# Attention and item ranking on eight cores: first block and key weights loaded as one array in half-lane pairs, second block split ahead of the queries' copy

**Profiler page.** How to read it: one execution, slowest core, us unless ns; L and a number is a source line. 1 busy time by engine, 2 the same in 40 slices (tenths; PEclk the granted TensorE clock), 3 DMA queues, 4 the chain that set the end, 5 groups by cost and what they waited for, 6 DMA issues and landing times.

```text
span 403.9 us, 5833 instructions; the slowest of 8 cores (398.6 to 403.9 us)
## 1 busy us (share of the span) xinstructions
PE 382.5 (95%) x1739; PEld 274.1 (68%) x1739; DVE 281.4 (70%) x1056; ACT 246.7 (61%) x692; POOL 90.5 (22%) x107
## 2 busy tenths in 40 slices
PE   5979999999999999999999999999999999999970
PEld 3968888688686888687686888686786885333330
DVE  1337788768868689868787688967898987422232
ACT  2257777767677677758667678667566675122232
POOL 4065312120322022211141131321333310100000
PEclk9698999999999999999999999999999999999995
DMA  7990384685437844485418845236525789999908
GB/s 197 351 347 32 109 257 157 209 248 202 156 124 246 273 183 173 170 311 183 159 77 313 267 163 196 99 123 234 181 74 206 275 289 315 337 341 343 322 1 317
DMA packets 18640, 86.46 MB, mean 214 GB/s; under 512 B 5648, under 2 KB 6576, under 8 KB 9392
## 3 DMA queue, kind: packets, MB, share of 16 engines
q1 hardware_dynamic: 15216, 81.19, 58.4%
q0 software_dynamic: 2384, 3.23, 2.9%
q10 hardware_dynamic: 1008, 1.66, 1.4%
HBM read 81.26 MB, written 4.81 MB: 213 GB/s over the span
## 4 chain that ended last, share of the span: by engine, by line
PE 84%; DVE 8%; ACT 3%; DMA 2%; issue 1%; ACTq 0%; DVEq 0%
PE k_ps L847 61%; PE logit_ps L891 20%; DVE x L692 3%; DMA ue_raw<-ue_l 2%; PE score_ps L874 1%; DVE weighted L676 1%; ACT k_ps L546 1%; PE logit_ps L901 1%; DVE x_lo_other L640 1%; ACT logits L624 1%; DVE neg_max L682 1%; ACT x_hi_now L496 0%; DVE weighted L652 0%; DVE x_lo_now L640 0%; ACT weighted L556 0%
## 5 line engine op out<-in xcount | busy, mean ns | idle before, releaser
L546 ACT ACTIVATE k_ps<-k_ps,q_t 128x200 f32<-128x200 f32 (+20 forms) x348 | 101.5, 353 | 38.5 <-PE k_ps L847 38.0
L450 POOL DMA_INDIRECT mask_bias<-masked_const,where x50 | 55.7, 1115 | 174.2 <-DMA mask_bias<-masked_const,where 172.4
L676 DVE SCALAR_TENSOR_TENSOR weighted<-k_ps,ve,weighted 128x512 f32<-128x512 f32 (+3 forms) x78 | 56.8, 728 | 50.5 <-ACT weighted L556 36.3
L891 PE MATMUL logit_ps<-items,cat 128*64 128x512 f32 (+1 forms) x416 | 86.5, 569 | 0.0
L847 PE MATMUL k_ps<-x_hi_other,ue_hi 128*128 128x512 f32 (+2 forms) x208 | 81.4, 391 | 4.1 <-DVE x_lo_other L645 4.1
L692 DVE CUSTOM_DVE_ANT_0 x<-x,attn 128x200 f32<-128x200 f32 (+16 forms) x336 | 85.0, 315 | 0.0
L847 PE MATMUL k_ps<-x_lo_other,ue_hi 128*128 128x512 f32 (+2 forms) x208 | 80.7, 388 | 0.0
L847 PE MATMUL k_ps<-x_hi_other,ue_lo 128*128 128x512 f32 (+2 forms) x208 | 80.7, 388 | 0.0
L847 PE MATMUL k_ps<-x_hi_now,ue_hi 128*128 128x512 f32 x192 | 76.4, 398 | 2.4 <-DVE x_lo_now L640 2.4
L847 PE MATMUL k_ps<-x_lo_now,ue_hi 128*128 128x512 f32 x192 | 75.4, 393 | 0.0
L847 PE MATMUL k_ps<-x_hi_now,ue_lo 128*128 128x512 f32 x192 | 75.4, 393 | 0.0
(11 more groups left out here) (106 smaller groups left out, 365.9 us busy)
## 6 DMA issues: line engine op xcount, KB each, us to landing
items<-items_l SPq DMA_DIRECT2D x48, 1024.0 KB, 10.9
x<-x_l SPq DMA_DIRECT2D x22, 1024.0 KB, 6.8
probs_out<-logits SPq DMA_DIRECT2D x7, 256.0 KB, 4.1
mask_bias<-logits POOLq DMA_DIRECT2D x1, 1562.5 KB, 11.9
mask_now<-mask_bias POOLq DMA_DIRECT2D x12, 128.0 KB, 4.2
we_raw<-we_l SPq DMA_DIRECT2D x1, 1024.0 KB, 11.1
x<-x_l SPq DMA_DIRECT2D x2, 512.0 KB, 12.4
items<-items_end SPq DMA_DIRECT2D x4, 212.0 KB
```

The lines of the kernel that those rows point to most:

```text
L450: nc.gpsimd.indirect_dma_start(out=mask_bias, out_offset=bass.IndirectOffsetOnAxis(ap=where[:, j:j + 1], axis=0), in_=masked_const[0:B], i ...
L546: made = nc.scalar.activation(th[:, m, cols], th[:, m, cols], ACT.Tanh, bias=q_t[:, m, row:row + 1])
L676: nc.vector.scalar_tensor_tensor(w, th[:, m, cols], ve[:, m:m + 1], w, ALU.mult, ALU.add).then_inc(weighted_made, 1)
L891: made = nc.tensor.matmul(logit_ps[side * B:(side + 1) * B, bank, 0:w], cat[:, half * KT + k], items[slot][:, k, side, 0:w], start=(opens ...
```

**Timings so far.**

| | before |
|---|---|
| median of 3 runs | 405.15 us |
| profiled execution, its own time | 405.71 us |
| span of its slowest core (core 1) | 403.9 us (all cores: 398.6 to 403.9) |
| TensorE busy | 382.5 us, 95% of the span |
| VectorE, ScalarE, GpSimd busy | 281.4, 246.7, 90.5 us |
| TensorE idle before the second block's first matmul | 2.4 us |
| TensorE idle before the first block's first matmul | 4.1 us |
| TensorE between 60 and 360 us | 299.11 us busy of 300 |
| share of TensorE in the chain that ended last | 84% |

**Task.**

```
q = last_memory @ We.T                                   # (512, 512)
k = einsum('bsh,ih->bsi', all_memory, Ue)                # (512, 200, 512), the largest product
score = einsum('bsh,h->bs', tanh(q[:, None, :] + k), Ve[0])
attn = softmax(score, axis=1)
ctx = einsum('bs,bsh->bh', attn, all_memory)
cat = concatenate([ctx, last_memory], axis=1)            # (512, 1024)
logits = cat @ item_matrix_transpose                     # (512, 12500)
logits = logits.at[rows, mask].set(-1e9)
return softmax(logits, axis=1)
```

**Patch.** The first block (424 columns) and the key weights (512 columns) lie side by side in one array in HBM, `first_l` (4 tiles, 128 lanes, 936 columns), and in one tile `first_raw`, in the place of the ring where `ue_raw` was. Each of the four feature tiles is loaded in two transfers: lanes 0 to 63 from SyncE's queue, lanes 64 to 127 from ScalarE's; both count on one semaphore, which is waited for at 32. Buffer 0 of x no longer holds the first block, so the load of block 4 waits for nothing, and the ring's place waits for the pooling of the first block too. ScalarE and VectorE split the second block ahead of the copy of the queries and the first tanh.

```diff
         we_raw = nc.alloc_sbuf_tensor_at("we_raw", [P, KT, H], F32, offset=ring_at + (RING - 1) * item_bytes)
-        ue_raw = nc.alloc_sbuf_tensor_at("ue_raw", [P, KT, H], F32, offset=ring_at + (RING - 2) * item_bytes)
+        first_raw = nc.alloc_sbuf_tensor_at("first_raw", [P, KT, HEAD + H], F32, offset=ring_at + (RING - 2) * item_bytes)
...
@@ -299,7 +299,7 @@
         @block.sync
         def _(sp):
             def load_x(t):
-                if t >= X_SLOTS:
+                if t > X_SLOTS:
 
                     sp.wait_ge(ctx_made, segments_before[t - X_SLOTS + 1])
                 if t == STEPS - 1:
@@ -338,22 +338,21 @@
                 elif slot == RING - 2:
 
                     sp.wait_ge(ue_lo_made, KT)
+                    sp.wait_ge(ctx_made, segments_before[1])
                 source = items_l[half, c] if c < FULL else items_end[half]
                 for part in parts:
                     k = slice(part * KT // 2, (part + 1) * KT // 2)
                     sp.dma_start(items[slot][:, k, :, 0:w], source[:, k]).then_inc(item_loaded[slot][part], 16)
 
 
+            def load_first(k):
+                sp.dma_start(first_raw[0:HALF, k], first_l[k, 0:HALF]).then_inc(first_loaded[k], 16)
+
             for k in range(KT - 1):
-                if k % 2 == 0:
-                    sp.dma_start(x[0][:, k, 0:HEAD], x_head_l[k]).then_inc(x_first_loaded[k], 16)
-                else:
-                    sp.dma_start(ue_raw[:, k], ue_l[:, k]).then_inc(ue_loaded[k], 16)
+                load_first(k)
             sp.dma_start(cat[:, KT:2 * KT], last_l).then_inc(last_loaded, 16)
             sp.dma_start(we_raw[:], we_l).then_inc(we_loaded, 16)
-            k = KT - 1
-            sp.dma_start(ue_raw[:, k], ue_l[:, k]).then_inc(ue_loaded[k], 16)
-            sp.dma_start(x[0][:, k, 0:HEAD], x_head_l[k]).then_inc(x_first_loaded[k], 16)
+            load_first(KT - 1)
             for n, k in enumerate((slice(0, KT // 2), slice(KT // 2, KT))):
                 sp.dma_start(x[1][:, k], x_l[0, :, k]).then_inc(x_second_loaded[n], 16)
             sp.dma_start(ve[:], ve_l).then_inc(ve_loaded, 16)
@@ -476,11 +475,8 @@
 
         @block.scalar
         def _(act):
-            for k in range(KT - 1):
-                if k % 2 == 0:
-                    act.dma_start(ue_raw[:, k], ue_l[:, k]).then_inc(ue_loaded[k], 16)
-                else:
-                    act.dma_start(x[0][:, k, 0:HEAD], x_head_l[k]).then_inc(x_first_loaded[k], 16)
+            for k in range(KT):
+                act.dma_start(first_raw[HALF:P, k], first_l[k, HALF:P]).then_inc(first_loaded[k], 16)
 
             halves = (slice(0, KT // 2), slice(KT // 2, KT))
 
@@ -496,8 +492,8 @@
                 nc.scalar.activation(hi_of(t)[:, k, w], raw_of(t)[:, k, w], ACT.Copy).then_inc(x_hi_made, 1)
 
             def split_first(k):
-                act.wait_ge(x_first_loaded[k], 16)
-                nc.scalar.activation(x_hi[0][:, k, 0:HEAD], x[0][:, k, 0:HEAD], ACT.Copy).then_inc(x_first_hi_made, 1)
+                act.wait_ge(first_loaded[k], 32)
+                nc.scalar.activation(x_hi[0][:, k, 0:HEAD], first_raw[:, k, 0:HEAD], ACT.Copy).then_inc(x_first_hi_made, 1)
 
             def lower_weighted(t):
 
@@ -557,8 +553,8 @@
                                      scale=ve[:, 0:1]).then_inc(weighed_first, 1)
 
             def split_ue(k):
-                act.wait_ge(ue_loaded[k], 16)
-                nc.scalar.activation(ue_hi[:, k], ue_raw[:, k], ACT.Copy).then_inc(ue_hi_made, 1)
+                act.wait_ge(first_loaded[k], 32)
+                nc.scalar.activation(ue_hi[:, k], first_raw[:, k, HEAD:HEAD + H], ACT.Copy).then_inc(ue_hi_made, 1)
 
             def take_last_early():
 
@@ -573,11 +569,11 @@
             act.wait_ge(ve_loaded, 16)
             act.wait_ge(seconds_set, 3)
 
+            split_x(1, 0)
+            split_x(1, 1)
             act.wait_ge(q_copied, 1)
             tanh(0, 0)
             weigh_first(0)
-            split_x(1, 0)
-            split_x(1, 1)
             for m in range(1, KT):
                 tanh(0, m)
 
...
@@ -739,25 +735,27 @@
 
             def split_ue(k):
                 dve.wait_ge(ue_hi_made, k + 1)
-                nc.vector.tensor_tensor(ue_lo[:, k], ue_raw[:, k], ue_hi[:, k].bitcast(F32),
+                nc.vector.tensor_tensor(ue_lo[:, k], first_raw[:, k, HEAD:HEAD + H], ue_hi[:, k].bitcast(F32),
                                         ALU.subtract).then_inc(ue_lo_made, 1)
 
             for k in range(KT):
                 split_ue(k)
                 split_first(k)
+            split_x(1, 0)
+            split_x(1, 1)
             dve.wait_ge(q_made, KT)
             nc.vector.tensor_copy(q_t[:], logit_ps[:, 0, 0:KT * B].rearrange("p (m b) -> p m b", m=KT)) \
                 .then_inc(q_copied, 1)
             dve.wait_ge(ve_loaded, 16)
             dve.wait_ge(seconds_set, 3)
-            for t in range(STEPS - 1):
-                if t > 0:
-                    fold_weighted(t - 1)
-                    first_half = range(len(segments[t - 1]) // 2)
-                    second_half = range(len(first_half), len(segments[t - 1]))
+            for m in range(1, KT):
+                weigh(0, m)
+            for t in range(1, STEPS - 1):
+                fold_weighted(t - 1)
+                first_half = range(len(segments[t - 1]) // 2)
+                second_half = range(len(first_half), len(segments[t - 1]))
...
-            "x_head_l": np.ascontiguousarray(x_head[core]),
+            "first_l": np.concatenate([x_head[core], ue_tiles], axis=2),
```

More of the change, by code:

```diff
@@ L30, with attention_rank @@
 LINE = 64
-def attention_rank(nc, x_head_l, x_l, x_near_l, x_end_l, last_l, we_l, ue_l, ve_l, items_l, items_end, hist, out):
+def attention_rank(nc, first_l, x_l, x_near_l, x_end_l, last_l, we_l, ve_l, items_l, items_end, hist, out):
     FULL_STEPS, _, KT, COLS = x_l.shape
     B = last_l.shape[2]
-    HEAD, NEAR, END = x_head_l.shape[2], x_near_l.shape[2], x_end_l.shape[2]
+    HEAD, NEAR, END = first_l.shape[2] - KT * P, x_near_l.shape[2], x_end_l.shape[2]
     step_cols = [HEAD] + [COLS] * FULL_STEPS + [NEAR, END]
@@ L128, in raw_of @@
         def raw_of(t):
-            return {last - 1: x_near, last: x_end}.get(t, x[t % X_SLOTS])
+            return {0: first_raw, last - 1: x_near, last: x_end}.get(t, x[t % X_SLOTS])
         def hi_of(t):
@@ L182, in attention_rank @@
         we_raw = nc.alloc_sbuf_tensor_at("we_raw", [P, KT, H], F32, offset=ring_at + (RING - 1) * item_bytes)
-        ue_raw = nc.alloc_sbuf_tensor_at("ue_raw", [P, KT, H], F32, offset=ring_at + (RING - 2) * item_bytes)
+        first_raw = nc.alloc_sbuf_tensor_at("first_raw", [P, KT, HEAD + H], F32, offset=ring_at + (RING - 2) * item_bytes)
+        assert KT * (HEAD + H) * 4 <= item_bytes
         steps_at = ring_at + (RING - 1) * item_bytes + KT * H * 4
@@ L205, in attention_rank @@
         logit_ps = ctx.enter_context(nc.psum_tensor("logit_ps", [P, 2, 512], F32))
-        ue_loaded = [sem(f"ue_loaded{k}") for k in range(KT)]
+        first_loaded = [sem(f"first_loaded{k}") for k in range(KT)]
         we_loaded = sem("we_loaded")
@@ L212, in attention_rank @@
         x_loaded = [sem(f"x_loaded{s}") for s in range(X_SLOTS)]
-        x_first_loaded = [sem(f"x_first_loaded{k}") for k in range(KT)]
         x_second_loaded = [sem(f"x_second_loaded{n}") for n in range(2)]
@@ L644, in split_first @@
                 dve.wait_ge(x_first_hi_made, k + 1)
-                nc.vector.tensor_tensor(x_lo[0][:, k, 0:HEAD], x[0][:, k, 0:HEAD], x_hi[0][:, k, 0:HEAD].bitcast(F32),
+                nc.vector.tensor_tensor(x_lo[0][:, k, 0:HEAD], first_raw[:, k, 0:HEAD], x_hi[0][:, k, 0:HEAD].bitcast(F32),
                                         ALU.subtract).then_inc(x_first_lo_made, 1)
@@ L752, in _ @@
             dve.wait_ge(seconds_set, 3)
-            for t in range(STEPS - 1):
-                if t > 0:
-                    fold_weighted(t - 1)
-                    first_half = range(len(segments[t - 1]) // 2)
-                    second_half = range(len(first_half), len(segments[t - 1]))
+            for m in range(1, KT):
[4 more added lines that the diff above has]
+                second_half = range(len(first_half), len(segments[t - 1]))
                 split_x(t + 1, 0)
-                if t > 0:
-                    split_folded(t - 1)
+                split_folded(t - 1)
                 split_x(t + 1, 1)
@@ L768, in _ @@
                 weigh(t, 1)
-                if t > 0:
-                    maximum(t - 1)
+                maximum(t - 1)
                 weigh(t, 2)
-                if t > 0:
-                    pool_memory(t - 1, first_half)
+                pool_memory(t - 1, first_half)
                 weigh(t, 3)
-                if 0 < t < STEPS - 2:
+                if t < STEPS - 2:
                     pool_memory(t - 1, second_half)
@@ L970 @@
```

(2 more changed lines are left out.)

**After the run.** Change in run time: -0.27%.

| | before | after |
|---|---|---|
| median of 22 runs each | 405.01 us | 404.33 us |
| ratio | 1 | 0.9973 (0.9961 to 0.9984) |
| profiled execution, its own time | 405.71 us | 403.94 us |
| slowest core, span | core 1, 403.9 us | core 0, 402.1 us |
| all cores, spans | 398.6 to 403.9 us | 397.5 to 402.1 us |

The median of the 15 others of the changed kernel is 403.94 us. So the change is worth 0.27%, some 1.1 us, where 3 us were forecast.

The account below looks back on a forecast made before the run. The prediction took TensorE to bound the kernel almost everywhere. From 405.15 us it took 2.3 for the hole and 0.8 for the clock, giving 402.05, say 402.1 us, range 400.2 to 404.2.

Parts of the forecast that it names:

- TensorE bounds the kernel, and what is won at the start is carried whole to the end: Whole kernel: past the first 40 us TensorE hardly waits, so a gain at the start should reach the end whole.
- The hole of 2.4 us goes, 2.3 us are removed: TensorE's wait from 26.05 to 28.45 us, between first and second block: earlier splits should remove about 2.3 us.
- The clock falls because of the hole; count half of its cost, 0.8 us: Just after TensorE's wait: lower clock loses 1.7 us, gone too if that wait brought it on; half counted, 0.8 us.
- The joined loads count for nothing: First block's loads: same bytes, fewer and longer rows; first pair within half a microsecond of 8.37 us, nothing counted.
- The strongest way to slower: First block: half-lane pairs 3 us later than 8.37, or lower clock for longer; time near 406.5 us; slower given 0.06.

**Why the prediction was wrong.**

**The cause.** The change was worth 1.1 us because the hole between the first and the second block stayed: 2.60 us in the mean of the cores before, 2.40 after. Both engines got their splits of the second block ahead of the queries' wait; but on VectorE they stand ahead of the copy of the queries as well, and they can't run before the data are in. On the slowest core of the changed kernel the queries were made at 20.35 us, and the copy started at 23.13, behind 2.36 us of splits whose data ScalarE passed on from 20.85. Tanh, weighing and the second block follow the copy. With that one copy moved ahead of VectorE's splits and nothing else changed, the hole was 0.83 us in the mean, and the kernel took 0.9885 of the time before (399.99 us) and not 0.9973 (403.94). The Trainium skill, *TensorE: Matmul & The Clock Gate*, section "Architectural detail: the array is 16× 32×32, not 1× 128×128", calls ScalarE's and VectorE's queues strictly first in, first out; the trace agrees: the copy was ready 2.8 us before it started.

**TensorE bounds the kernel, and what is won at the start is carried whole to the end.** Half right. It is carried to near 300 us: 2.04 us in the mean of the cores. Then 0.66 us of it goes: the stretch from there to the last score matmul takes 87.30 us in the mean and not 86.64 (86.26 on a core that doesn't wait there). GpSimd's mask additions come as late as its chain of 50 scatters ends; where that is after 240 us they may fall beside VectorE's tightest steps and stretch its pooling operations there (one to 1.34 us from 0.36), and TensorE waits up to 1.7 us at a late score, near 326 us. Of the 16 cores before and after, the six whose last scatter was issued before 240 us don't wait; of the other ten seven wait 0.5 to 1.7 us. With 30 of the 50 scatters left out no core waits, in either kernel. The kernel before has this loss too, on two cores; the changed one has it on five, and its scatters ended 18 us later in the mean. Why they did isn't settled. With the load of block 4 held back until the first block was pooled, as in the kernel before, 10 of the 18 us were gone in the mean, but the cores of that one execution lie 46 us apart and the time (0.9962) was not distinguishable; and with the joined loads alone, block 4's early load among them, the last scatter was issued at 240 us in the mean of cores 2 to 5, and at 242 on the same cores before.

**The hole of 2.4 us goes, 2.3 us are removed.** This is the step that failed. It was argued that the second block's data are in by about 19 us and both splits done before the queries are. The first half held: in the changed kernel ScalarE's first split starts at 18.5 to 20.1 us on the cores. But the prediction took the queries' end from the slowest core of the kernel before (23.7 us; 21.5 in the mean of its cores), the joined loads brought it forward (20.0 in the mean, 20.35 on the slowest core after), and it didn't count VectorE's 2.36 us against the copy that stands behind them. With the new order alone, the loads as before, the hole was gone on the three cores whose first block started as late as on the core that was read (10.1 to 10.3 us); on the other five it was 0.6 to 3.25 us. ScalarE's split also waits for Ve, 2 KB issued behind the second block, and on all eight cores that load ended the wait. On the slowest core the first half of the block was in at 17.8 us, the second at 19.6 and Ve at 19.7; by these landings and the lengths of the splits the copy could have started some 1.2 us sooner without the wait for Ve. That is an estimate, and no run tried it.

**The clock falls because of the hole; count half of its cost, 0.8 us.** The link was right, and it gave little since the hole stayed: the stretch from the second block to near 300 us, 273.5 us on a core whose clock doesn't fall, took 1.6 us more than that before and 1.3 more after in the mean. With the copy of the queries moved ahead of VectorE's splits it took 0.2 more. In one profiled execution each of before, after and all variants but the joined loads alone, 56 cores, 37 of the 40 with a hole of 2.0 us or more fell to the level of 1.2 GHz in it or just behind it, and none of the 14 with a hole of 1.5 us or less; of two in between one did.

**The joined loads count for nothing.** Mis-sized. ScalarE got the first pair at 6.33 us on the slowest core after, and at 8.37 on the slowest before; in the mean of the cores the first block starts 1.35 us sooner and the second 1.78. With the joined loads alone, the splits in their old order, the kernel took 0.9963: as much as the whole change had won. With the new order alone it took 0.9985. So that the kernel got faster, as forecast, owes more to a term that was counted at nothing than to the step that was to bring it.

**The strongest way to slower**, half-lane pairs landing 3 us later than 8.37 us or a longer time at the lower clock in the first block, did not happen: the pairs landed sooner.

**What to carry to other kernels.**

When work is moved up in an engine's list, look at what it now stands in front of, and ask whether its own data will be there: an instruction that waits holds up all behind it, here the 0.42 us copy that ScalarE's tanh and TensorE's next block hung on. Recompute both arrivals under the whole change, not each from the trace before; here one half of the change brought forward the very moment that the other half was timed against. Read them on every core: on five of eight the new order held the copy back even with the loads as before. And a gain on the bounding engine lasts only as far as the next engine's slack: look for the stretch, however late, in which that one is nearly full.

**What the runs showed of the hardware.**

- Ve's 2 KB, issued behind 1 MB of the second block on the same queue, took 13.7 us from issue to landing on the slowest core and landed 0.2 us behind that block (19.7 against 19.6 us).
- Half-lane pairs of 3.7 KB rows brought the first tile pair sooner than two full-lane loads of 1.7 and 2 KB rows: ScalarE started on it at 5.74 and not 7.09 us in the mean of the cores, and the first block's first matmul came 1.35 us sooner too. Whether the longer rows or the halved lanes did it wasn't tried.
- Where the clock fell once in or behind the hole, the stretch from the second block to near 300 us took 274.9 to 275.1 us against 273.5 without a fall: 1.4 to 1.6 us beyond the hole's own length on 11 cores of before and after, and 2.8 us on two others.
- A pooling operation of VectorE beside a GpSimd addition took 1.34 us and not 0.36. With 30 of the 50 scatters left out, so that most of the additions came earlier, TensorE's waits near 326 us were gone.
